# Similarity on 64-row halves with an early residual, and a separate last-token column, scaled keys and a new engine order behind the experts

## The diff under test

- The context and the query and key weights lie twice, on rows 0 to 63 and 64 to 127; each similarity bank is computed from one half of the rows. The first search no longer waits in rounds with the second.
- The residual's variance, reciprocal root and spread come ahead of the expert splits on ScalarE and GpSimd; fewer and otherwise placed keep-warm matmuls.
- x1 is added in two instructions, with the last column's square as an extra column of x1's statistics; the router matmul is repeated to 119 columns, and the variance one to 128.
- Behind the experts the last column is added, squared and normed by itself. The squares of the own tokens use a column each for sum and square sum. Keep-warm matmuls there are gone.
- Keys are scaled by 8 and queries by 1/32, so maxima and exponentials need no factor; the factor 1024 of the probabilities moves to the copies behind the transposes.
- The constants of the thought norms come in five pieces; a matrix of 64/D takes their means, so no copy of them is needed; the order of all four engines is new; x3 plus its biases is now one VectorE addition.

```diff
-            pe.matmul(bank[0][0:CD, 0:SEQ], wqk0[:, 0:CD], ctxk[:, 1:1 + SEQ], start=True, stop=True).then_inc(proj_mm, 1)
-            pe.matmul(bank[1][0:CD, 0:1 + SEQ], wqk0[:, CD:2 * CD], ctxk[:, :], start=True, stop=True).then_inc(proj_mm, 1)
-            pe.wait_ge(q0_ready, 1)
-            pe.wait_ge(k0_ready, 1)
+            wq0, wk0 = (ctx0[half, 1 + SEQ:] for half in halves)
             for i in range(2):
-                pe.matmul(bank[2 + i][:, 0:1 + SEQ], qT0[:, i * P:(i + 1) * P], kT0[:, :], start=True, stop=True).then_inc(sim_ready, 1)
+                keys = slice(0, 1 + P) if i == 0 else slice(1 + P, 1 + SEQ)
+                mm = pe.matmul(bank[1][:, keys], wk0, ctx0[halves[1], keys], start=True, stop=True)
+                if i == 1:
+                    mm.then_inc(proj_k, 1)
+                pe.matmul(bank[4 * i][:, 0:P], wq0, ctx0[halves[0], 1 + i * P:1 + (i + 1) * P], start=True, stop=True).then_inc(proj_q, 1)
+            for i in range(2):
+                pe.wait_ge(q0_ready, i + 1)
+                if i == 0:
+                    pe.wait_ge(k0_ready, 1)
+                pe.matmul(bank[2 + i][:, 0:1 + SEQ], qT0[halves[i], i * P:(i + 1) * P], kT0[halves[i], :], start=True, stop=True).then_inc(sim_ready, 1)
...
-            warm_rounds(3, 6, 4)
+            warm_rounds(4, 6, 3)
             pe.wait_ge(ln_rstd, 1)
             pe.matmul(bank[5][:, 0:P], rstd[:, 0:1].broadcast_to([P, P]), ident, start=True, stop=True).then_inc(ln_spread, 1)
-
-            warm_rounds(7, 9, 3)
-            warm_rounds(9, 10, 2)
+            warm_rounds(6, 10, 3)
...
+            keep_warm(1, bank[7])
+            norm_mean(1, x1s, TC + 1)
             pe.wait_ge(rwsum_ready, 1)
             for kt in range(KT):
-                pe.matmul(bank[6][:, 0:2 * (NE + 1)], x1[:, kt, 1:TC], rwx[:, kt, :].unsqueeze(1).broadcast_to([P, 2, NE + 1]),
+                pe.matmul(bank[6][:, 0:WIDE * (NE + 1)], x1[:, kt, 1:TC], rwx[:, kt, :].unsqueeze(1).broadcast_to([P, WIDE, NE + 1]),
...
+                mm = pe.matmul(bank[7][:, 0:P], sq[:, kt, 1:TC], onesD[:, :], start=(kt == 0), stop=(kt == KT - 1))
             mm.then_inc(ln_var, 1)
-            for kt in range(KT):
-                mm = pe.matmul(bank[3][:, 0:1], onesD[:, :], sq[:, kt, 0:1], start=(kt == 0), stop=(kt == KT - 1))
-            mm.then_inc(last_sq, 1)
...
-            keep_warm(2)
-            norm_mean(2, x2, TC)
-
-            for m in range(KT):
-                mm = pe.transpose(bank[3][:, m * P:(m + 1) * P], x2[:, m, 1:TC], ident)
-            mm.then_inc(x2t_mm, 1)
-            keep_warm(2)
-            norm_squares(2)
...
+            def last_stats():
+
+                pe.wait_ge(lastx_ready, 1)
+                for kt in range(KT):
+                    mm = pe.matmul(bank[6][:, 300:302], onesD[:, :], lastx[:, kt, :], start=(kt == 0), stop=(kt == KT - 1))
+                mm.then_inc(last_mean, 1)
...
+            def own_columns():
+
+                pe.wait_ge(ln_sq, 2)
+                for n, src in enumerate((x2, sq)):
+                    for kt in range(KT):
+                        mm = pe.matmul(bank[1][:, n:n + 1], src[:, kt, 1:TC], onesD[:, 0:1], start=(kt == 0), stop=(kt == KT - 1))
+                mm.then_inc(ln_var, 1)
...
+            act.wait_ge(var0_mm, 1)
+            act.activation(vare[:, :], bank[4][:, 256:258], ACT.Copy, bias=EPS).then_inc(var0_ready, 1)
+            act.activation(xmean[:, :], bank[4][:, 258:259], ACT.Copy).then_inc(xmean_ready, 1)
...
+            pool.wait_ge(var0_ready, 1)
+            pool.wait_ge(ones_ready, 1)
+            link("pool", pool, pool.tensor_tensor(rstd[:, :], vare[:, :], mhalf[:, :], ALU.pow))
+            pool.tensor_scalar(rstd[:, :], rstd[:, :], gam[:, 2:3], None, ALU.mult).then_inc(ln_rstd, 1)
...
-            dve.tensor_tensor(x1[:, :, :], pairs(bank[4][:, 0:KT * TC]), res0[:, :, :], ALU.add).then_inc(ln_x, 1)
+            dve.tensor_tensor(x1[:, :, 0], pairs(bank[4][:, 0:KT * TC])[:, :, 0], res0[:, :, 0], ALU.add)
+            link("dve", dve, dve.tensor_tensor(x1[:, :, 1:TC], pairs(bank[4][:, 0:KT * TC])[:, :, 1:TC], res0[:, :, 1:TC], ALU.add))
+            for kt in range(KT):
+                square = dve.tensor_scalar(x1s[:, kt, TC:], x1[:, kt, 0:1], x1[:, kt, 0:1], None, ALU.mult)
+            square.then_inc(ln_x, 1)
...
-            dve.scalar_tensor_tensor(x2[:, :, :], pairs(bank[4][:, 0:KT * TC]), 1 / WS, x1[:, :, :], ALU.mult, ALU.add).then_inc(ln_x, 1)
+            link("dve", dve, dve.scalar_tensor_tensor(lastx[:, :, 0], sums[:, :, 0], 1 / WS, x1[:, :, 0], ALU.mult, ALU.add))
+            dve.tensor_tensor(lastx[:, :, 1], lastx[:, :, 0], lastx[:, :, 0], ALU.mult).then_inc(lastx_ready, 1)
+            dve.scalar_tensor_tensor(x2[:, :, 1:TC], sums[:, :, 1:TC], 1 / WS, x1[:, :, 1:TC], ALU.mult, ALU.add).then_inc(ln_x, 1)
...
-                link("dve", dve, dve.tensor_reduce(mx[:, two], pairs(scores_bank(j)[:, :], 2), AXX, ALU.max))
-                dve.tensor_scalar(nb[:, two], mx[:, two], -HD ** -0.5 / WS, math.log(PS), ALU.mult, ALU.add).then_inc(s_max, 1)
+                dve.tensor_reduce(nb[:, two], pairs(scores_bank(j)[:, :], 2), AXX, ALU.max, negate=True).then_inc(s_max, 1)
...
+            def variance(n):
                 dve.wait_ge(c_mean, n)
-                link("dve", dve, dve.tensor_copy(cmean[:, :], bank[6][:, 300:302]))
-                link("dve", dve, dve.scalar_tensor_tensor(nvar[:, :], cmean[:, 0:1], cmean[:, 0:1], cmean[:, 1:2], ALU.mult, ALU.subtract))
-                dve.tensor_scalar(cvar[:, :], nvar[:, :], -factor * WS ** 2, eps * WS ** 2, ALU.mult, ALU.add).then_inc(c_var, 1)
+                link("dve", dve, dve.tensor_scalar(nvar[:, :], mean64, mean64, EPS_FFN * WS ** 2, ALU.mult, ALU.subtract))
+                dve.scalar_tensor_tensor(cvar[:, :], square64, WS, nvar[:, :], ALU.mult, ALU.subtract).then_inc(c_var, 1)
...
+                dve.scalar_tensor_tensor(x3b[:, :], bank[1][:, 0:D], 1 / WS, x2b[:, :], ALU.mult, ALU.add).then_inc(x3b_ready, 1)
...
         "pe": (
-            "own_spread masks.0 last_query own_q last_scores scores.0 masks.1 last_turn scores.1 last_values masks.2 last_column "
-            "turn.0 last_project scores.2 aggregate turn.1 turn.2 turn.3 first.0 values.0 turn.4 turn.5 second.0 turn.6 values.1 "
-            "first.1 values.2 turn.7 values.3 values.4 values.5 second.1 values.6 values.7 first.2 own_turn own_x3 second.2 first.3 "
-            "own_norm_turn gates second.3 broadcast "),
+            "constants.0 last_stats own_columns own_means constants.1 last_query x2_turn own_spread constants.2 last_scores "
+            "constants.3 own_q constants.4 last_turn masks.0 last_values scores.0 last_column masks.1 scores.1 masks.2 last_project "
+            "scores.2 turn.0 turn.1 aggregate turn.2 turn.3 first.0 turn.4 values.0 values.1 second.0 turn.5 first.1 values.2 "
+            "turn.6 second.1 turn.7 first.2 values.3 values.4 values.5 values.6 values.7 second.2 own_turn first.3 own_x3 second.3 "
+            "broadcast own_norm_turn gates "),
...
```

More of the change, by code:

```diff
@@ L48 @@
 PS = 1024.0
+KS, QS = 8.0, 1 / 32
+NCONST = 5
 FIRST_CHUNK = 7
@@ L51 @@
 LAG = 4
+WIDE = 7
 NSTAGE = 4
@@ L108, in chip_program @@
         bank = [ctx.enter_context(nc.psum_tensor(f"bank{i}", [P, 512], F32)) for i in range(8)]
-        ctx0, wkv = sb("ctx0", [CD, 1 + SEQ + 2 * CD]), sb("wkv", [CD, 2 * D])
-        ctxk, wqk0 = ctx0[:, 0:1 + SEQ], ctx0[:, 1 + SEQ:]
+        ctx0, wkv = sb("ctx0", [P, 1 + SEQ + P]), sb("wkv", [CD, 2 * D])
+        ctxk = ctx0[0:CD, 0:1 + SEQ]
+        halves = [slice(n * CD, (n + 1) * CD) for n in range(2)]
         xT, gam, pack = sb("xT", [P, KT, TC]), sb("gam", [P, 4]), sb("pack", [P, PACK_W])
-        onesD, ones16, mhalf = sb("onesD", [P, P]), sb("ones16", [P, P], F16), sb("mhalf", [P, 2])
+        onesD, ones16, ones64, mhalf = sb("onesD", [P, P]), sb("ones16", [P, P], F16), sb("ones64", [P, P], F16), sb("mhalf", [P, 2])
         one, maskb, identb, pick16 = sb("one", [P, 1]), sb("maskb", [P, SEQ], BF16), sb("identb", [P, P], BF16), sb("pick16", [P, NE], F16)
@@ L379, in _, with keys, values_projected @@
             mm.then_inc(mean0_mm, 1)
[L382 to L390, removed]
+            def keys():
+                pe.wait_ge(in_kv, 16)
+                pe.wait_ge(q0_ready, 2)
+                for ft in range(KT):
+                    mm = pe.matmul(bank[0][:, ft * SEQ:(ft + 1) * SEQ], wkv[:, ft * P:(ft + 1) * P], ctxk[:, 1:1 + SEQ], start=True, stop=True)
+                mm.then_inc(kv_mm, 1)
+            def values_projected():
+                for kt in range(2):
+                    mm = pe.matmul(bank[1][:, kt * D:(kt + 1) * D], ctxk[:, 1 + kt * P:1 + (kt + 1) * P], wkv[:, D:2 * D], start=True, stop=True)
+                mm.then_inc(kv_mm, 1)
+            keys()
+            for kt in range(KT):
+                pe.matmul(bank[4][:, 258:259], xT[:, kt, 1:TC], onesD[:, 0:1], start=(kt == 0), stop=(kt == KT - 1))
```

(120 more changed lines are left out.)

172 lines of the change are left out of this document (90 added, 82 removed), and 8 rows, old and new, of the table text.

## The program it belongs to

```python
# 1. graph: sim from the 64-wide context, top 76 of 256 per row, sigmoid, symmetrised
sim = einsum('bhnd,bhmd->bnm', Q, K) / (sqrt(d) * H)
A = sigmoid(sim) * (sim >= kth_largest(sim));  A = (A + A.T) * 0.5
x = x + (1 - g) * layernorm(x) + g * A
# 2. mixture of 16 experts, top 4, on layernorm(x)
x = x + sum_e score_e * ((up_e + 1) * gate_e * sigmoid(1.702 * gate_e)) @ down_e
# 3. causal attention, 16 heads of 16: queries from layernorm(x), keys and values from the context
x = x + softmax(q @ k.T / 4 + causal) @ v @ Wout
# 4. four thought steps on the last token, then a gated broadcast to all tokens
thought = layer_norm(x)[:, -1] @ agg_w + agg_b
for _ in range(4):
    thought += gelu(layer_norm(thought) @ d1_w + d1_b) @ d2_w + d2_b
x = x + layer_norm(x + sigmoid(x @ gate_w + gate_b) * (thought @ bc_w + bc_b))
```

## Baseline

| What | Value |
|---|---|
| time, median of 3 (lowest to highest) | 121.46 us (121.33 to 121.50) |
| the profiled execution's own time | 121.4 us |
| its span, slowest core (all cores) | 119.3 us (116.0 to 119.3) |
| busy PE, DVE, ACT, POOL | 90%, 73%, 53%, 26% |
| chain that ended last: PE, DVE, issue, POOL | 66%, 18%, 8%, 3% |
| projections L368, L369 in that chain | 1.04 us, 0.87 us |
| keep-warm matmuls L342 in that chain, from 21.67 us | 1.73 us, to 23.40 us |
| x1 add L1058, x2 add L1189 | start at 24.77 us, at 73.47 us |

### Its profile

One profiled execution on the slowest core, in us unless ns is written; L12 is line 12 of the kernel. 1 busy time (PEld: TensorE's weight loads), 2 busy tenths in 40 slices (PEclk: granted clock), 3 DMA queues, 4 the chain that ended last, 5 costly groups with the idle time before them and its releaser, 6 DMA issues.

```text
span 119.3 us, 2993 instructions; the slowest of 8 cores (116.0 to 119.3 us)
## 1 busy us (share of the span) xinstructions
PE 106.9 (90%) x1141; PEld 86.9 (73%) x1141; DVE 86.7 (73%) x314; ACT 63.5 (53%) x149; POOL 31.3 (26%) x50
## 2 busy tenths in 40 slices
PE   6899999989999999999999999999796999769910
PEld 1267763679989999998999998863374899546700
DVE  0149999445865955899999971678999988866361
ACT  4105798651968766886677781113879822111100
POOL 4102899973000124990000000200001101114210
PEclk9999999997799999999999999999999555555555
DMA  2799999999999999562765100000000000000001
GB/s 65 131 297 310 313 307 326 332 359 348 325 350 319 324 333 354 216 163 56 223 174 139 48 0 0 5 0 0 0 0 5 3 5 0 5 0 5 0 0 44
DMA packets 5071, 17.55 MB, mean 147 GB/s; under 512 B 705, under 2 KB 1025, under 8 KB 5058
## 3 DMA queue, kind: packets, MB, share of 16 engines
q1 hardware_dynamic: 5058, 17.37, 46.3%
HBM read 17.24 MB, written 0.13 MB: 146 GB/s over the span
## 4 chain that ended last, share of the span: by engine, by line
PE 66%; DVE 18%; issue 8%; POOL 3%; ACT 2%; POOLq 1%; DVEq 0%
PE bank L478 17%; PE bank L496 8%; PE bank L342 8%; DVE mx L1317 4%; PE bank L475 4%; PE bank L611 3%; DVE chain L1152 2%; PE bank L722 2%; PE bank L729 2%; PE bank L373 2%; PE bank L386 2%; PE bank L624 2%; PE bank L389 1%; PE bank L670 1%; PE bank L348 1%
## 5 line engine op out<-in xcount | busy, mean ns | idle before, releaser
L478 PE MATMUL bank<-xn,slots 128*128 128x129 f32 x192 | 24.0, 278 | 0.3 <-DVE res L1132 0.3
L478 PEld LDWEIGHTS bank<-xn,slots 128*128 128x128 f32 x192 | 22.8, 194 | 0.5 <-issue 0.5
L342 PE MATMUL bank<-ones 128*128 128x512 f16 x31 | 11.2, 513 | 1.2 <-POOL mhalf L937 1.2
L496 PE MATMUL bank<-h,slots 128*128 128x129 f32 x88 | 11.4, 276 | 0.0
L826 ACT ACTIVATE g<-bank,gb 128x129 f32<-128x129 f32 x24 | 7.5, 362 | 5.8 <-PE bank L478 5.8
L496 PEld LDWEIGHTS bank<-h,slots 128*128 128x128 f32 x88 | 10.5, 191 | 0.0
L1152 DVE SCALAR_TENSOR_TENSOR chain<-stage,chain 128x512 f16<-128x512 f32 x13 | 9.4, 751 | 0.4 <-ACT chain L863 0.4
L1013 POOL TENSOR_TENSOR crstd<-cvar,mhalf 128x1 f32<-128x1 f32 x5 | 2.7, 547 | 25.7 <-DVE cvar L1254 25.7
L954 POOL TENSOR_TENSOR slots<-slots 128x1536 f16<-128x1536 f32 x3 | 9.3, 3105 | 0.0
L1132 DVE TENSOR_SCALAR u<-bank,ub 128x129 f32<-128x129 f32 x24 | 7.2, 345 | 2.6 <-PE bank L478 2.6
L863 ACT ACTIVATE chain<-stage 128x512 f16<-128x512 f32 x13 | 7.8, 618 | 1.5 <-DMA stage<-in_chain 1.3
(11 more groups left out here) (292 smaller groups left out, 230.6 us busy)
## 6 DMA issues: line engine op xcount, KB each, us to landing
slots<-in_experts SPq DMA_DIRECT2D x16, 768.0 KB, 18.5
stage<-in_chain SPq DMA_DIRECT2D x13, 256.0 KB, 3.2
pack<-in_pack SPq DMA_DIRECT2D x1, 605.0 KB, 8.6
late<-in_late SPq DMA_DIRECT2D x1, 256.0 KB
xT<-in_xT SPq DMA_DIRECT2D x1, 129.0 KB, 2.2
wkv<-in_wkv SPq DMA_DIRECT2D x1, 128.0 KB, 3.5
out_x<-slots SPq DMA_DIRECT2D x1, 128.0 KB, 1.8
ctx<-in_ctx SPq DMA_DIRECT2D x1, 96.2 KB, 2.5
```

The source lines that it names most:

```text
L342: pe.matmul(b[:, :], ones16[:, :], ones16[:, :].unsqueeze(1).broadcast_to([P, 4, P]), start=True, stop=True)
L478: mm = pe.matmul(o, w32(e, which, kt, m), x[:, kt, :], start=(kt == 0), stop=(kt == KT - 1))
L496: mm = pe.matmul(o, w32(e, 2, kt, m), h[e % RING][:, kt, :], start=False, stop=(last and m == kt == KT - 1))
```

## Timing with the edit

The kernel now needs 1.6% more time.

The changed kernel takes 123.77 us (median of four runs, 122.17 to 123.88) against 121.44 us (121.33 to 121.50) for the kernel before in the same comparison. The ratio is 1.0158, 95% interval 1.0115 to 1.0201: slower by 1.6%. The medians alone differ by 2.3 us, or 1.9%. The profiled execution took 122.17 us, the lowest of the four, with a span of 120.3 us on its slowest core, core 4; in the three others, which left no trace, the slowest core's span is 121.8 to 122.1 us. So the trace shows the mechanisms, but only the smaller part of the loss.

A forecast was written before the change was run, and what follows sets the result against it. Bounds: VectorE's top-k search until 22.3 us, a TensorE-bound expert loop, and a tail shared by VectorE's maxima, TensorE and the last token's serial chain. 121.46 - 2.1 (early) - 2.7 (tail) = 116.7 us, range 114.2 to 119.6.

The forecast's parts named there:

- the clock behind the experts: Behind the experts: durations taken at full clock; a fall to half was named only as a risk, slower given 0.07.
- The prediction's warning: Behind the experts: clock falling at 82 us doubles 3.19 and 3.61 us of TensorE work, about 123.5 us; slower 0.07.
- The early gain: Before the expert loop: search and mask gains less about 0.5 us, net 2.1 us, passed on by the TensorE-bound loop.
- the second top-k search would no longer wait for its similarities: Early stage: 64-row halves close a 0.43 us wait and start the search about half a microsecond sooner, 0.9 us.
- keep-warm matmuls would no longer hold up the mask's matmuls: Early stage: residual first lets eight keep-warm matmuls keep pace with the search instead of running until 23.40 us, 1.7 us.
- smaller additions: Early stage: the split x1 add, its squares and the wider logit matmul give back about 0.5 us.
- residual first: Early stage: the residual comes first, so the four matmuls after the mask, not the keep-warm queue, end last; 1.7 us.
- The tail: Behind the experts: sooner maxima, no scaling instructions and a shorter thought chain, less an extra VectorE add, net 2.7 us.
- the eight scaling instructions between maxima: Tail, VectorE: eight instructions of 0.17 us between maxima go, 1.4 us.
- The last maxima to the end: Tail: copies leaving five thought steps count 0.6 us, against 0.4 for another VectorE add and gates behind the broadcast.
- the start of the maxima: Tail: last column ready about 2.3 us after the sum instead of 4.3; own tokens, feeding the maxima, gain perhaps 1.1.

## Review

### Why the prediction was wrong

The forecast was 116.7 us, 4.8 us faster, with 114.2 to 119.6 us as the range. Measured were 123.77 us, 2.3 us slower than before. The prediction failed at three steps: the clock behind the experts, which it took as full, and two gains, 2.1 us in the early stage and 2.7 us in the tail, that mostly didn't come. The first decides the sign.

**The clock behind the experts (main cause).** The prediction took the durations behind the experts from rows at full clock. It named the fall of the clock only as the strongest way to the other side, and it gave slower 0.07. That way is what happened. The change removed three pairs of 512-column keep-warm matmuls behind the experts. What is left there keeps TensorE busy, but mostly with matmuls of one or two columns, and on six of eight cores the granted clock falls to 0.50 (the level of 1.2 GHz) between 73 and 77 us, for 3.4 to 10 us. In one profiled execution, two cores that reach this point at the same 72.8 us start their first attention maxima at 81.9 us with the clock at 1.00 and at 84.3 us with it at half. The stretch from the sum behind the experts to VectorE's last instruction is 42.3 us at full clock, and 43.5, 44.6 and 46.1 us with 3.4, 6.8 and about 10 us at half clock: the fall costs about a third of the time it lasts. A core that is both late at the sum (72.8 us) and longest behind it (46.1 us) would have a span of 121.8 us with the 2.9 us that follow; that is an estimate from this trace, and it meets the 121.8 to 122.1 us of the slowest cores in the three longer executions.

With the three pairs put back and nothing else changed the kernel took 120.66 us, 3.1 us less, and turned from slower (ratio 1.0158) to faster (0.9943). The kernel before without its three pairs took 122.22 us (ratio 1.0066), with the clock down on seven of eight cores.

The prediction's warning put its own size at 6.8 us, from a fall at 82 us that lasts into the next one and doubles all of TensorE's work; the real fall comes sooner, ends by about 84 us and is worth some 3 us. That the warned 123.5 us lie so near the measured 123.77 us is luck: a fall priced at twice its cost made up for two gains that mostly failed. The Trainium skill, "TensorE: Matmul & The Clock Gate", section "Part 1: The HAM clock gate", says that the array's clock is released by recent activity as seen in a window that runs freely, so where it changes depends on how the work lies against that window. The trace agrees: with the same instructions the clock stays at 1.00 from 74 to 82 us on two cores, and its mean there is 0.50 to 0.79 on the six others.

**The early gain, 2.1 us forecast.** The forecast was that the second top-k search would no longer wait for its similarities (0.9 us), that keep-warm matmuls would no longer hold up the mask's matmuls (1.7 us), and that smaller additions would cost 0.5 us. The mask starts 1.0 us sooner (20.39 us instead of 21.38 us on core 0): this term was right. The 1.7 us came only in part, and only on some cores. On core 0 TensorE still came to the mask's matmuls only at 21.63 us, and from the end of the mask to the x1 add it is 1.9 us as before; the x1 add came 0.9 us sooner in all, 23.2 instead of 24.1 us. On cores 2, 3, 6 and 7 it is 1.3 us, against 2.5 us on core 6 before, the core that the forecast was read from. And even the 0.9 us were lost behind it. The prediction took for granted that the expert loop would pass an earlier x1 on. But "residual first" put ScalarE's splits of two experts (each weight into a high and a low part) behind waits for TensorE (3.04 and 2.43 us), the splits feed 3.1 us subtractions on GpSimd, and the first norm's roots queue behind those until 27.6 us on five of eight cores. At full clock the time from the x1 add to the sum behind the experts rose from 47.2 us (cores 4 and 7 before) to 48.3 to 49.7 us (seven cores after). A gain that nobody forecast hides part of this: before, the granted clock also fell to 0.50 for some us between 24 and 32 us on the six other cores, where the same stretch took 48.7 us, and after the change it does so only on core 2. On core 0 the sum behind the experts starts at 72.8 us before and after. With the keep-warm pairs, and the splits put back ahead of these waits, the sum started at 71.4 us or sooner on all cores and the kernel took 119.70 us (ratio 0.9864), 1.0 us less than with the pairs alone.

**The tail, 2.7 us forecast.** Taken at full clock (core 0 of both kernels) the stretch from the sum to VectorE's last instruction is 42.26 us against 43.11 us: 0.85 us, a third of the forecast. Taking out the eight scaling instructions between maxima was sized rightly at 1.4 us: first to last maxima takes 6.4 us instead of 7.8 us. The last maxima to the end gained 0.3 us (26.7 against 27.0 us), near the 0.2 us forecast. The step that failed is the start of the maxima, forecast 1.1 us sooner after the sum and measured 0.8 us later (9.2 against 8.4 us). In the new order TensorE does the masks and the last token's values between the own queries and their scores. The own queries are ready no later (6.8 us after the sum against 7.1), but their scores start 1.5 us behind them instead of 0.5 us. This is TensorE and VectorE there, core 0 of the changed kernel at full clock:

```profile
79.35 0.82 PE L628 MATMUL bank<-maskb,identb 128*128 128x512 bf16 x3
80.10 1.04 PE L737 MATMUL bank<-val,plT 128*16 128x257 f32 x4
81.07 0.82 PE L637 MATMUL bank<-slots,q 32*128 32x512 f16 x9
```

```profile
79.56 0.42 DVE L1391 SCALAR_TENSOR_TENSOR q<-bank,q 128x256 f16<-128x256 f32 x1
...
81.93 1.29 DVE L1397 TENSOR_REDUCE nb<-bank 128x2 f32<-128x512 f32 x2
```

In the kernel before, core 0:

```profile
79.85 0.42 DVE L1311 SCALAR_TENSOR_TENSOR q<-bank,q 128x256 f16<-128x256 f32 x1 [0.44 <-ACT q L890]
...
80.33 0.82 PE L595 MATMUL bank<-slots,q 32*128 32x512 f16 x9
```

After the change the low parts of the queries start at 79.56 us and take 0.42 us. The scores start only at 81.07 us, behind the matmuls of the last token's values (1.04 us, in f32). No run moved this piece alone, so its size is read from the trace and not shown by an experiment. The new end order, with the gates behind the broadcast, was tested: taking it back, with the keep-warm matmuls in place, made the stretch 1.7 us longer on undisturbed cores, 44.3 us against 42.6 us. By this figure the tail would have been longer than before without it.

### What to carry to other kernels

Before keep-warm matmuls are taken out, or wide matmuls replaced by narrow ones, look at the granted clock of that stretch on every core, and price the stretch at half clock too; a busy share of 100% was no protection here. When a result is moved forward in time, follow it through the queues of all engines to its user: an instruction that now waits ahead of a long, independent one moves the long one as well. Where several executions differ by more than their noise, ask which of them the trace is of. Compare cores of one execution that differ in the clock alone; they give its cost without a further run.

### What the runs showed of the hardware

- A VectorE instruction was held up for the whole length of a GpSimd one. A VectorE instruction on 16 elements a row, with two SBUF tiles and a column as inputs, took 3.05 us beside a GpSimd subtraction of 3.09 us, and 0.23 us in the changed kernel, where no such subtraction ran beside it. The 8-maximum and the replacing instructions of the search, with one SBUF tile, ran beside the same subtraction in their usual 0.41 to 0.42 us. The Trainium skill, "GPSIMD Engine Reference", section "1. Specifications", says that GpSimd's SBUF interfaces are shared with VectorE and contend with instructions in a 2-port mode or with two SBUF inputs. The trace agrees for the instruction with two SBUF inputs.
- Matmuls took nearly twice their time where the profile's granted clock reads 1.00. At 6.5 to 10 us of the changed kernel four key matmuls took 1.13 us on core 3 and 2.07 us on core 4. Over the first 21 us the granted clock reads 1.00 on core 4, the slower one, and 0.84 on core 3, so at the start of an execution it has to be checked against durations. The cause is open. It decides when the residual's variance reaches ScalarE (9.4 or 12.3 us), and with it x1: the earliest adds, at 22.0 us, are on the quick cores.
- Two matmuls on 64 rows each, in different halves of the array, ran side by side: in the trace the key and the query projection start together at 4.00 us, and on core 0 the four passes of both similarity banks took 1.23 us, against 2.05 us before.
